# Narrower node windows for the edge sums of a graph layer: 22 and 12 columns in place of 24 and 14

**Profile.** The page is one execution under the profiler, slowest core; times in us unless marked ns, Lnnn a source line. Parts: engine busy times, 40 slices in busy tenths (PEclk is TensorE's granted clock), DMA queues, the critical chain, the costliest instruction groups (busy, mean ns, idle before and its releaser), DMA issues.

```text
span 527.0 us, 9969 instructions
## 1 busy us (share of the span) xinstructions
PE 427.0 (81%) x3216; PEld 321.7 (61%) x3216; DVE 367.6 (70%) x989; ACT 172.2 (33%) x402; POOL 376.9 (72%) x388
## 2 busy tenths in 40 slices
PE   0319986999999997987887887887887888788797
PEld 0218873677777774764664665665665666577476
DVE  6986646788788887666767766757666757767642
ACT  1852234352432342232412414214214223331400
POOL 8347776677777777777777777777777777777730
PEclk9999999799999999899999999999999999999999
DMA  6192224422222222222222222222222222222210
GB/s 176 36 231 59 52 58 117 98 65 63 63 58 62 63 60 63 57 57 61 63 57 60 63 60 59 60 57 60 63 57 63 62 59 59 66 55 56 58 37 10
DMA packets 30209, 35.31 MB, mean 67 GB/s; under 512 B 7104, under 2 KB 23708, under 8 KB 30111
## 3 DMA queue, kind: packets, MB, share of 16 engines
q0 software_dynamic: 11776, 24.14, 17.7%
q1 hardware_dynamic: 17082, 9.78, 7.3%
q10 hardware_dynamic: 1296, 0.71, 0.5%
HBM read 30.44 MB, written 4.16 MB: 66 GB/s over the span
## 4 chain that ended last, share of the span: by engine, by line
PE 71%; issue 12%; DVE 7%; DMA 5%; POOL 3%; ACT 1%; DVEq 0%; SPq 0%; POOLq 0%
PE acc L817 21%; PE out_ps L385 15%; PE misc L299 10%; PE out_ps L367 8%; PE acc L436 5%; POOL G L503 3%; PE node_ps L355 3%; PE node_ps L800 3%; PE misc L800 2%; PE out_ps L369 2%; ACT union_a L666 1%; DMA cnt_table<-union_a 1%; DMA G<-h_table,src_t 1%; PE out_ps L800 1%; DVE vv L937 1%
## 5 line engine op out<-in xcount | busy, mean ns | idle before, releaser
L503 POOL DMA_INDIRECT G<-h_table,src_t x368 | 360.3, 979 | 126.4 <-issue 103.9
L817 PE MATMUL acc<-oh,G 128*128 128x224 f16 (+1 forms) x782 | 139.4, 303 | 59.7 <-issue 53.9
L1106 DVE TENSOR_TENSOR S<-S,acc 128x384 f32 x196 | 107.5, 548 | 79.4 <-PE acc L817 78.5
L817 PEld LDWEIGHTS acc<-oh,G 128*128 128x128 f16 x782 | 68.1, 100 | 124.2 <-issue 89.5
L1095 DVE TENSOR_SCALAR oh<-iota,seg 128x384 f16<-128x384 f16 (+1 forms) x395 | 104.2, 322 | 10.5 <-issue 10.5
L385 PE MATMUL out_ps<-w_all,union_a 128*128 128x128 f32 (+1 forms) x768 | 94.0, 276 | 0.0
L462 DVE TENSOR_TENSOR union_a<-S,acc 128x512 f32<-128x512 f32 (+1 forms) x100 | 67.0, 675 | 33.1 <-PE acc L436 20.2
L385 PEld LDWEIGHTS out_ps<-w_all,union_a 128*128 128x128 f32 (+1 forms) x768 | 89.3, 189 | 0.1
L299 PE MATMUL misc<-hh,union_c 128*128 128x256 f16 x575 | 76.4, 278 | 0.0
L334 ACT ACTIVATE hN<-node_ps 128x1024 f32<-128x1024 f32 x25 | 25.6, 1023 | 152.4 <-PE node_ps L355 144.9
L327 ACT ACTIVATE dg<-id,wmask 128x128 f16<-128x128 f16 x200 | 60.8, 389 | 0.0
(11 more groups left out here) (112 smaller groups left out, 225.9 us busy)
## 6 DMA issues: line engine op xcount, KB each, us to landing
G<-h_table,src_t POOLq DMA_INDIRECT x368, 2.6
h_table<-hh SPq DMA_DIRECT2D x5, 320.0 KB, 3.4
out_dram<-os SPq DMA_DIRECT2D x24, 64.0 KB
src_row<-in_src_dram SPq DMA_DIRECT2D x23, 64.0 KB, 3.1
xs<-in_x_dram SPq DMA_DIRECT2D x4, 320.0 KB, 5.2
w_all<-in_L_gnn_W_node_dram SPq DMA_DIRECT2D x1, 512.0 KB
union_a<-cnt_table SPq DMA_DIRECT2D x2, 200.0 KB, 2.5
piece_table<-rc_p SPq DMA_DIRECT2D x1, 300.0 KB, 3.0
```

What stands on the lines that cost most here:

```text
L503: nc.gpsimd.indirect_dma_start(out=G[:, slot, :], out_offset=None, in_=h_table[:, :], in_offset=bass.IndirectOffsetOnAxis(ap=index, axis=0 ...
L817: last = nc.tensor.matmul(window[:, :, 0:w], G[:, 2 * g_slot + a, part * D:(part + 1) * D], oh[:, o, a, 0:R * w].rearrange("p (t n) -> p t ...
L1106: nc.vector.tensor_tensor(span, span, window[:, :, 0:w], ALU.add).then_inc(s_add, 1)
```

**Starting point.**

| | before |
|---|---|
| median of 3 runs | 529.89 us (528.47 to 530.26) |
| the profiled execution | 528.76 us |
| its span, first to last instruction | 527.0 us |
| outside the span | 1.76 us |
| PE busy | 427.0 us (81%) |
| DVE busy | 367.6 us (70%) |
| POOL busy | 376.9 us (72%) |
| ACT busy | 172.2 us (33%) |
| gathers | 368, mean 979 ns each |

**Reference program.**

```python
h = jnp.maximum(_layernorm(x, axis=-1), 0.0)
hW = jnp.einsum('nd,tdf->tnf', h, W_edge) + b_edge[:, None, :]
msg = hW[etypes, src]
seg = dst * 16 + etypes
counts = jax.ops.segment_sum(jnp.ones(msg.shape[0]), seg, num_segments=N * 16)
msg = msg / counts[seg][:, None]
agg = jax.ops.segment_sum(msg, dst, num_segments=N)
hN = jnp.einsum('nd,tdf->tnf', h, W_node) + b_node[:, None, :]
out = x + relu(hN[ntypes, jnp.arange(N)] + agg)
```

**Modification.**

```diff
@@ -38,8 +38,8 @@
     PAIRS = (NT + 1) // 2
-    W = 24
-    W0 = 14
+    W = 22
+    W0 = 12
     RING = 4 * P
```

**Outcome.** The edit saved 0.61% of the run time.

The first comparison gave 526.71 us for the changed kernel (5 runs, 525.49 to 530.04) and 529.74 us for the kernel before (5 runs, 528.47 to 530.26): a ratio of 0.9939, interval 0.9911 to 0.9968, 0.6% faster. The time lies inside the range and 2.2 us under the forecast. The first comparison's interval and the first repeat's do not touch, so one comparison of this kernel is worth less than its interval says; that is the first thing to explain.

What follows compares the result with a forecast made beforehand. POOL's stream of gathers was taken to bound the kernel from 200 to 490 us. Front 0.74 plus tail 0.27 us, with middle and gathers' lengths at nothing, took 529.89 to 528.9 us; range 525.7 to 531.2 us.

Steps and rivals of the forecast that it cites:

- What bounds the kernel: PE bounds 45 to 55 and 130 to 200 us; from 200 to 490 us POOL's gathers, 1.25 us each, set the pace.
- rival with PE as the bound: PE sets the time after all: 10.6 us saved over 196 pairs, 519 us; chance 0.04.
- Prices: Savings per pair: matmuls 54 ns, 0.105 us in the counting stage; 32 ns per DVE add, 7 ns per one-hot.
- Front, 0.74 us: Before 103 us: counts 0.63 us earlier, two more pairs 0.11, so POOL and its last gather come 0.74 us earlier.
- Middle, nothing: From 103 to 490 us: 9 us of shorter sums on PE, all hidden by the stream of gathers.
- Gathers' lengths, a tie: 200 to 400 us: first fetch part moves 0.154 us earlier, holds a gather 0.56 us; later parts stop costing 0.25 + 0.31.
- Tail, 0.27 us: After 501.66 us: sums of three pairs and a single tile, two adds and two one-hots shorten by 0.27 us.
- first rival: Fewer hits: fetch one-hots hold up gathers less, 0.3 us a group, 3 us in ten groups, 525.9 us; chance 0.34.
- signs of being wrong: Last gather moving 2 us or more, PE busy again after 200 us, or last-gather-to-end time, 21.2 us, changing over 0.5 us.
- sum of 1.0 us: Whole kernel: 0.74 us from the front plus 0.27 from the tail, taking 529.89 us to 528.9; chance 0.50.
- either rival: Fewer hits on gathers, 525.9 us, chance 0.34; or more hits, 4.8 us slower, 533.7 us, chance 0.11.

Runs made afterwards that it cites:

- w20_11: Changed kernel with windows narrowed further, from 22 and 12 to 20 and 11 columns: 532.37 us, ratio 1.002 to the kernel before.
- short_before: Kernel before (24 and 14 columns) with fetch one-hots built as 25 short tensor_scalar operations: 522.56 us, ratio 0.9854 to the kernel before.
- nofetch kernels: Both widths with most of the fetch one-hots' comparison left out from block 1 on: 521.66 us at 24 and 14 columns, 521.94 at 22 and 12.
- short kernels: Both widths with fetch one-hots as 25 short operations: 522.56 us at 24 and 14 columns; 522.32 and, repeated, 521.48 at 22 and 12.
- after_third: Second repeat of the changed kernel, no edit: 529.61 us against 530.70 of the kernel before, ratio 0.9979.
- after_again: First repeat of the changed kernel, no edit: 529.64 us against 529.88 of the kernel before, ratio 1.0001.
- nofetch_after: Changed kernel (22 and 12 columns) with most of the fetch one-hots' comparison left out from block 1 on: 521.94 us, ratio 0.9859 to the kernel before.

**Why the prediction was right or wrong.**

- **What bounds the kernel:** right for the time as a whole. POOL's stream and its gathers' lengths decide, and PE does not: in w20_11 PE is busy 296.3 us from 130 to 490 us, for 307.8 in the kernel before, and the time is no better. The rival with PE as the bound falls. One stage was misread: from 130 to 200 us PE was called the bound at 69.35 of 70 us, yet after the change it is busy 66.73, while the 55 gathers there take 53.55 us as before.
- **Prices:** right for DVE's add (32 ns, as worked out) and for a pair at full clock (0.06 for 0.054 us) and in the counting stage (0.11 for 0.105; the 0.13 us that the prediction takes off there stands in no row, and without it the price would be 0.119, too near to tell). The one-hots lose 13 and 17 ns, not 7, which nothing waits for. No row has a 192-column matmul's own time on PE; since a pair's sums shorten by the full amount, columns and not the weight load set the pace there. By the prediction's estimate of 107 ns a load from the Trainium skill, "TensorE: Matmul & The Clock Gate", section "LDWEIGHTS (loading the stationary operand)", half of it would have come at full clock, 0.03 us; the trace does not agree. At 20 and 11 columns that begins to end: the sums go from 1.02 to 0.97 us, where the same price asks for 0.08.
- **Front, 0.74 us:** right in its first part, wrong in what it assumed of POOL. The six pairs give 0.67 of the 1.44 us by which the counts end earlier (0.63 worked out); the other 0.77 is an earlier start of the first pair's sums (41.20 for 41.97 us), which varies by execution as the first gather's does. Counted from the first gather, the last batch of counts starts after 40.76, 40.73 and 40.75 us in the three profiles of the changed kernel, for 41.36 before: 0.6 us each time, the steadiest effect of the change. The step that failed is "if the gathers keep their lengths", and it is the counting stage that breaks it. A gather of 1.35 us recurs there every 5.53 us, where the loop of two batches and a pair takes 5.53 us on the chain: the counting one-hots meet the same gather in every turn. This one starts 0.25 us ahead of the gather at 47.33 us:

```profile
47.08 0.79 DVE L1066 TENSOR_TENSOR union_c<-relq,union_b 128x1232 f16<-128x1232 f16 x1
```

  The excess before 103 us rises from 3.7 to 5.1 us and takes 1.4 of the 2.35 us of waits. It is not the width alone that does this, since short_before has 5.8 at 24 and 14 columns; waits and longer gathers stand in for each other. By the start of the 55th gather, counted from the first, the front gained 0.94, 0.78 and 0.57 us in the three profiles of the changed kernel (73.36 before), but nothing between the nofetch kernels (72.75 and 72.77). The mean of the three is 0.76, the forecast's 0.74, but it came as 2.35 us of waits less 1.4 to 1.8 us of longer gathers, which the prediction did not have: that the term fits is luck in part.
- **Middle, nothing:** right in the time. The expected sign, PE idle from 200 to 490 us up by its saving, did not show in the first profile (50.4 for 51.5 us); in the repeats it rose by 3.5 and 0.5 us. That PE spent the rest at the lower clock fits the granted clock from 200 to 400 us, 0.96, 0.97 and 0.97 for 0.99, and is not shown beyond that.
- **Gathers' lengths, a tie:** right in what lengthens a gather, wrong as a step. That the fetch one-hots do it is shown by the nofetch and the short kernels, some 8 us each, and by the 186 gathers. The inference of the Trainium skill, "SBUF — State Buffer", section "Who interferes with whom", that a tensor_tensor does not hold up descriptor generation, is not borne out for these one-hots: gathers of 1.42 and 1.47 us start inside them below. The prediction moved each fetch part by 0.154 us against the gathers, as if all groups and executions had one timetable, and asked for the first part ahead of a gather in most groups. It stood so, at a cost, in 1 of the 10 groups from 200 to 400 us in the first profile, and in 0 and 1 in the repeats. This is that group:

```profile
271.94 0.76 DVE L290 TENSOR_TENSOR union_c<-src_r,union_d 128x1152 f16<-128x1152 f16 x1
272.09 1.42 POOL L503 DMA_INDIRECT G<-h_table,src_t  x1 [0.30 <-issue]
...
273.79 0.68 DVE L290 TENSOR_TENSOR union_c<-src_r,union_d 128x1024 f16<-128x1024 f16 x1
273.81 1.47 POOL L503 DMA_INDIRECT G<-h_table,src_t  x1 [0.30 <-issue]
```

  It also shows that a hit does not save the later parts: the second costs 0.53 more. What the runs show instead is that the place of a part differs from group to group and from execution to execution, 7.6 to 11.0 us of excess for one and the same kernel. The outcome of that term, no gain on balance, agrees with the mean of the three (9.2 for 10.0); its working does not.
- **Tail, 0.27 us:** right on PE's chain, where it was worked out, but not from the last gather to the end, where the prediction would have it read: that changed by -0.05, +1.18 and +0.53 us, since the chain does not wait for the last gather itself. The chain from the first edge matrices after the sums at 501.66 us to the last, before and then after:

```profile
502.34 1.80 PE out_ps L385 x16
...
519.86 3.64 PE out_ps L385 x32
```

```profile
501.73 1.81 PE out_ps L385 x16
...
519.03 3.64 PE out_ps L385 x32
```

  That is 17.52 us before and 17.30 after, 0.22 less; without the first of the three pairs, whose sums lie ahead of this stretch, 0.21 was worked out. It is 17.30 in after_third too. In after_again it is 18.83, and 1.56 us of that is the clock: the granted clock is at its lower level for most of these 4 us, a mean of 0.57:

```profile
511.00:515.00 4.00, 4.00 (x19) 3.34 (x19) 2.88 (x5) 0.00 (x0) 0.00 (x0) 0.57 0.05 13
```

```profile
511.35 3.44 PE out_ps L367 x16
```

  The same 16 matmuls took 1.88 us in the profiles before and after. PE had been busy 10.02 of the 11 us ahead of that window there, 10.76 in the kernel before. In nofetch_after they take 3.49 us.
- **The forecast:** 528.9 us, no change to be told, with a sign. The first comparison says 0.6% faster, 526.71, near the first rival's 525.9, and on the side, faster by over 0.3%, that was given 0.37; the repeats lie within 0.3%. The rival's mechanism, fewer hits, is not in the profiled execution (11.0 us of excess for 10.0); the other four runs have no trace. In after_third it is in part (7.6), in a comparison that gave 0.9979. All three comparisons together lie nearer to the sum of 1.0 us than to either rival, and do not show that it is more than nothing. Two of the prediction's own signs of being wrong came in the repeats: in after_third the last gather starts 2.1 us earlier (33.06 + 470.6 us for 505.81), and in after_again the tail is longer by over 0.5 us. So the range held for reasons wider than the terms that were added up. Why the first median was about 3 us under those of 23 later runs stays open; the spread of the gathers' excess (3.4 us) and of the first gather's start (1.7 us) is of that size.

**What to carry to other kernels.**

When one engine's stream sets the pace, ask for each stage what that stream waits for and what lengthens its steps; time taken from a wait can return in the steps, as here 1.4 to 1.8 of 2.35 us did. A term that rests on two engines' relative timing, to a tenth of a microsecond, is a spread and not a forecast: widen the range by it, and repeat the comparison before believing a change of half a per cent. And a row that shows the bound engine held up by another is a better lead than the change under study: it was worth 8 us here, the change about 1, if anything.

**What the runs showed of the hardware.**

- A gather on GpSimd that starts while DVE runs a float16 tensor_tensor of 1024 or 1152 columns takes longer by the time from its start to the operation's end, less 0.12 us: up to 1.47 for 0.94 us. The 186 gathers told of above, of seven profiles, fit this to 0.01 us. Inside a float32 reciprocal of 2.65 us, or a float32 tensor_tensor of 0.69 us that reads PSUM, a gather takes its 0.94 us. The same comparison as tensor_scalar operations of 128 columns costs a gather 0.03 to 0.07 us in the group shown, though DVE is busy longer.
- The transfers between counts and pieces differ between executions of nearly the same program, 2.58 to 4.45 us for one of them.
- From 200 to 400 us the granted clock was lower in all three profiles after the change (0.96, 0.97 and 0.97 for 0.99), from 400 to 490 us in the first alone (0.96 for 1.00); where a half-speed stretch falls behind the last gather it costs 1.6 us for one group of 16 matmuls, and where POOL's stream sets the pace nothing that shows.
